# Graph attention with an adjacency bias: the sync engine's transfers put on a new timetable

## The diff under test

The sync engine's list is put in another order, and some pieces move. Each stacked row of k and q becomes a call of its own with its own slot (`K_ROWS_AT`, `Q_ROWS_AT`, `Q_SECOND_AT`), one to three rows in a slot, in place of four rows at once; two rows of q's second half are issued after the next group has begun. In a unit's slot the adjacency load now comes first. The stores of split k and q are issued three slots after their piece ends, in place of one; weight loads, reloads of x and the stores of y two slots after, in place of one (the last item's stores of y stay at one). The load of the heads for the output projection is parted from the load of the residual x: the heads are asked for four units ahead and wait for the projection two tiles before to have been computed; the residual is asked for one unit ahead, with the wait for y's store that both had, three units ahead. The pieces of a batch item from the second group on, and the statistics of x, all start four units earlier, and two pieces of the first item are one unit narrower. What is computed, and the number and size of transfers, stay as they are.

```diff
@@ -40,7 +40,6 @@
 PAIR = 2 * HPG
 NP = U // PAIR
 LEAF = 128
-OUT_AHEAD = 3
 DEEP = 4
 ADJ_AHEAD = 2
 RAWS = 2
@@ -83,20 +82,20 @@
 def schedule():
 
     kqz = (4, 4, 4, 1, 4, 1)
-    pieces = pieces_of(0, V, run(0, 2, 2, 2, 2)) + pieces_of(1, KQZ, run(8, 3, 3, 3, 1, 3, 1))
+    pieces = pieces_of(0, V, run(0, 2, 2, 2, 2)) + pieces_of(1, KQZ, run(8, 2, 3, 3, 1, 2, 1))
     for b in range(B):
         at = b * U
-        pieces += pieces_of(b * G + 2, KQZ, run(at + 24, *kqz)) + pieces_of(b * VH + 1, V, run(at + 42, 3, 3, 3, 3))
-        pieces += pieces_of(b * G + 3, KQZ, run(at + 54, *kqz))
+        pieces += pieces_of(b * G + 2, KQZ, run(at + 20, *kqz)) + pieces_of(b * VH + 1, V, run(at + 38, 3, 3, 3, 3))
+        pieces += pieces_of(b * G + 3, KQZ, run(at + 50, *kqz))
         if b + 1 < B:
-            pieces += pieces_of(b + 1, LN, [(at + 72 + 4 * t,) for t in range(NT)])
-            pieces += pieces_of((b + 1) * G, KQZ, run(at + 104, *kqz)) + pieces_of((b + 1) * VH, V, run(at + 122, 3, 3, 3, 3))
-            pieces += pieces_of((b + 1) * G + 1, KQZ, run(at + 134, *kqz))
+            pieces += pieces_of(b + 1, LN, [(at + 68 + 4 * t,) for t in range(NT)])
+            pieces += pieces_of((b + 1) * G, KQZ, run(at + 100, *kqz)) + pieces_of((b + 1) * VH, V, run(at + 118, 3, 3, 3, 3))
+            pieces += pieces_of((b + 1) * G + 1, KQZ, run(at + 130, *kqz))
         else:
             pieces += pieces_of(b, OUT, run(at + 110, 3, 3) + run(at + 118, 3, 3) + run(at + 126, 2) + run(at + 130, 1) +
                                 run(at + 133, 1, 1))
         if b:
-            pieces += pieces_of(b - 1, OUT, [range(at + 73 + 4 * t, at + 76 + 4 * t) for t in range(NT)])
+            pieces += pieces_of(b - 1, OUT, [range(at + 69 + 4 * t, at + 72 + 4 * t) for t in range(NT)])
     pieces.sort()
     assert all(p[0][-1] < q[0][0] for p, q in zip(pieces, pieces[1:]))
     return [((), kind, 0, i) for kind, i in LN + KQZ] + pieces
@@ -104,10 +103,12 @@
 
 PIECES = schedule()
 NUMBER = {piece[1:]: n for n, piece in enumerate(PIECES)}
-STACK_K, STACK_Q = (18, 2, 2, 18), (21, 18, 18, 22)
+K_ROWS_AT = ((18, 18, 18, 22), (6, 10, 14, 18), (6, 10, 14, 18), (14, 18, 18, 22))
+Q_ROWS_AT = ((22, 22, 26, 26), (18, 18, 22, 22), (18, 18, 22, 22), (22, 22, 26, 26))
+Q_SECOND_AT = (UPG - 2, UPG - 2, UPG + 2, UPG + 2)
 SPLIT = ("k", "q", "ln")
 ROWS4 = P // HD
-STATS, STATS_STEP = 35, 4
+STATS, STATS_STEP = 31, 4
 STATS_END = STATS + STATS_STEP * NT
 DIRECT = PRODUCTS_ALL - NP // 2
 END_LOADS = UNITS - UPG + 10
@@ -300,23 +301,20 @@
                 else:
                     sp.dma_start(q_split[:, :, cols], qf[:].bitcast(F32)).then_inc(s_qdr, 16)
 
-            def stack_k(g):
+            def stack_k(g, r):
 
                 sp.wait_ge(s_kdr, 16 * 2 * (g + 1))
-                for r in range(ROWS4):
-                    sp.dma_start(k_stack[r * HD:(r + 1) * HD, g % 2].bitcast(F32),
-                                 k_split[:, r % 2, :].rearrange("(h d) n -> d h n", d=HD)).then_inc(s_kst, 16)
-
-            def stack_q(g, half):
+                sp.dma_start(k_stack[r * HD:(r + 1) * HD, g % 2].bitcast(F32),
+                             k_split[:, r % 2, :].rearrange("(h d) n -> d h n", d=HD)).then_inc(s_kst, 16)
+
+            def stack_q(g, half, r):
 
                 cols = slice(half * HALF, (half + 1) * HALF)
                 if g:
                     sp.wait_ge(s_qk, (g - 1) * UPG + (half + 1) * UPG // 2)
                 sp.wait_ge(s_qdr, 16 * (2 * g + half + 1))
-                for r in range(ROWS4):
-                    sp.dma_start(q_stack[r * HD:(r + 1) * HD, :, cols].bitcast(F32),
-                                 q_split[:, r // 2, cols].rearrange("(h d) n -> d h n", d=HD)
-                                 ).then_inc(s_qst[half], 16)
+                sp.dma_start(q_stack[r * HD:(r + 1) * HD, :, cols].bitcast(F32),
+                             q_split[:, r // 2, cols].rearrange("(h d) n -> d h n", d=HD)).then_inc(s_qst[half], 16)
 
             def load_x(b, t):
                 sp.dma_start(x_ln[:, t % 2, :], x[b, t * P:(t + 1) * P, :]).then_inc(s_x[t % 2], 16)
@@ -345,18 +343,21 @@
                 sp.dma_start(o_split[n // NP % 2, :, n // 4 % G, :, cols].rearrange("s p n -> p s n"),
                              o_hl[:].bitcast(F32)).then_inc(s_ost, 16)
 
-            def load_out_inputs(b, t):
+            def load_heads(b, t):
 
                 rows = slice(t * P, (t + 1) * P)
-
-                if b or t >= 2:
-                    sp.wait_ge(s_y[t % 2], 16 * ((b * NT + t) // 2))
-                sp.dma_start(x_res[:, t % 2, :], x[b, rows, :]).then_inc(s_xr[t % 2], 16)
-
+                if (b, t) >= (0, 2):
+                    sp.wait_ge(s_piece, NUMBER["out", b - (t < 2), (t - 2) % NT] + 1)
                 sp.wait_ge(s_ost, 16 * (b * NP + (G - 1) * 4 + t // 2 + 1))
                 for part in (HI, LO):
                     sp.dma_start(o_in[:, t % 2, part].bitcast(F32), o_split[b % 2, part, :, :, rows].rearrange("g p n -> p g n")
                                  ).then_inc(s_oin[t % 2], 16)
+
+            def load_residual(b, t):
+
+                if b or t >= 2:
+                    sp.wait_ge(s_y[t % 2], 16 * ((b * NT + t) // 2))
+                sp.dma_start(x_res[:, t % 2, :], x[b, t * P:(t + 1) * P, :]).then_inc(s_xr[t % 2], 16)
 
             def load_end():
 
@@ -376,26 +377,33 @@
                     sp.wait_ge(s_y[t % 2], 16 * ((B - 1) * (NT // 2) + t // 2 - 1))
                 sp.dma_start(x_end[t % 4], x[B - 1, t * P:(t + 1) * P, :]).then_inc(s_xend[t % 4], 16)
 
-            def after_piece(n, kind, g, i):
-
-                if kind == "ln" and i + 2 < NT:
-                    sp.wait_ge(s_piece, n + 1)
-                    load_x(g, i + 2)
-                if kind in ("k", "q"):
-                    if g:
-                        sp.wait_ge(s_kst if kind == "k" else s_qst[i], 16 * ROWS4 * g)
-                    sp.wait_ge(s_lo, splits_before(n + 1))
-                    store_half(kind, i)
+            def store_split(n, kind, g, i):
+
+                if g:
+                    sp.wait_ge(s_kst if kind == "k" else s_qst[i], 16 * ROWS4 * g)
+                sp.wait_ge(s_lo, splits_before(n + 1))
+                store_half(kind, i)
+
+            def next_weights(n, kind, g, i):
+
                 if kind in QK_WEIGHTS and i == 1 and g + 1 < B * G:
                     sp.wait_ge(s_piece, n + 1)
                     load_weights(QK_WEIGHTS.index(kind), g + 1)
                 if kind == "v" and i == NT // TPV - 1 and g + 1 < B * VH:
                     sp.wait_ge(s_piece, n + 1)
                     load_v_weights(g + 1)
-                if kind == "out":
-                    sp.wait_ge(s_evac, n + 1)
-                    done = x_res[:, i % 2, :] if g + 1 < B else x_end[i % 4]
-                    sp.dma_start(y[g, i * P:(i + 1) * P, :], done).then_inc(s_y[i % 2], 16)
+
+            def next_x(n, kind, b, t):
+
+                if kind == "ln" and t + 2 < NT:
+                    sp.wait_ge(s_piece, n + 1)
+                    load_x(b, t + 2)
+
+            def store_y(n, b, t):
+
+                sp.wait_ge(s_evac, n + 1)
+                done = x_res[:, t % 2, :] if b + 1 < B else x_end[t % 4]
+                sp.dma_start(y[b, t * P:(t + 1) * P, :], done).then_inc(s_y[t % 2], 16)
 
             load_x(0, 0)
             load_x(0, 1)
@@ -414,44 +422,59 @@
                     load_v_weights(0)
                     load_adj(0)
                     load_adj(1)
-                after_piece(n, kind, g, i)
-                if kind == "q":
-                    stack_q(0, i)
-                elif (kind, i) == ("k", 1):
-                    stack_k(0)
-
-            for u in range(UNITS + TAIL):
+                next_x(n, kind, g, i)
+                if kind in QK_WEIGHTS:
+                    store_split(n, kind, g, i)
+                    next_weights(n, kind, g, i)
+                for r in range(ROWS4):
+                    if kind == "q":
+                        stack_q(0, i, r)
+                    elif (kind, i) == ("k", 1):
+                        stack_k(0, r)
+
+            for u in range(UNITS + TAIL + 1):
                 g, s = divmod(u, UPG)
                 b, ub = divmod(u, U)
-                for n, kind, x_of, i in finished_at(u - 1):
-                    after_piece(n, kind, x_of, i)
                 if u % HPG == LEAD and u // HPG + 2 < TILES:
                     load_adj(u // HPG + 2)
-                if g + 1 < B * G:
-                    if s == STACK_Q[g % G]:
-                        stack_q(g + 1, 0)
-                    if s == STACK_K[g % G]:
-                        stack_k(g + 1)
-                    if s == UPG - 1:
-                        stack_q(g + 1, 1)
+                for n, kind, x_of, i in finished_at(u - 3):
+                    if kind in QK_WEIGHTS:
+                        store_split(n, kind, x_of, i)
+                for r in range(ROWS4):
```

(26 more changed lines are left out.)

## What the kernel has to compute

```python
# x: (8, 1024, 512), adj: (8, 1024, 1024), W*: (512, 512), all float32
h = jnp.maximum(_layernorm(x, axis=-1), 0.0)
x = x + _L0_gnn_ref(h, adj, adj, L0_gnn_Wq, L0_gnn_Wk, L0_gnn_Wv, L0_gnn_Wo)

def _L0_gnn_ref(x, spatial_encoding, edge_encoding, Wq, Wk, Wv, Wo):
    B, N, D = x.shape
    H = NUM_HEADS   # 16
    hd = D // H     # 32
    scale = D ** (-0.5)
    q = split_heads(x @ Wq.T)
    k = split_heads(x @ Wk.T)
    v = split_heads(x @ Wv.T)
    bias = (spatial_encoding + edge_encoding)[:, None]
    a = jnp.einsum('bhnd,bhmd->bhnm', q, k) * scale + bias
    row_nonzero = jnp.any(a != 0, axis=-1, keepdims=True)
    a = jnp.where(row_nonzero, a, -jnp.inf)
    p = jax.nn.softmax(a, axis=-1)
    p = jnp.where(jnp.isnan(p), 0.0, p)
    o = jnp.einsum('bhnm,bhmd->bhnd', p, v)
    o = o.transpose(0, 2, 1, 3).reshape(B, N, D)
    return o @ Wo.T
```

## Where the time went without the edit

| | |
|---|---|
| median of 3 runs | 2948.39 us (2946.57 to 2948.81) |
| the profiled execution | 2958.7 us, span 2956.9 us |
| PE busy | 2790.8 us (94%) |
| VectorE, ScalarE, GpSimd busy | 2151.5 us (73%), 1969.1 us (67%), 745.3 us (25%) |
| DMA | 530.32 MB, mean 179 GB/s, queue q1 62.9% of 16 engines |
| mean granted TensorE clock | 0.968 |
| chain that ended last | PE 77%, DMA 12%, DVE 6%, SP's queue 2% |

### One profiled run, no edit

One profiled execution on the slowest core, in us unless ns is written; L12 is line 12 of the kernel. 1 busy time (PEld: TensorE's weight loads), 2 busy tenths in 40 slices (PEclk: granted clock), 3 DMA queues, 4 the chain that ended last, 5 costly groups with the idle time before them and its releaser, 6 DMA issues.

```text
span 2956.9 us, 60277 instructions
## 1 busy us (share of the span) xinstructions
PE 2790.8 (94%) x23360; PEld 2252.9 (76%) x23360; DVE 2151.5 (73%) x4165; ACT 1969.1 (67%) x3537; POOL 745.3 (25%) x1078
## 2 busy tenths in 40 slices
PE   4799999999999999998999989999899999999998
PEld 3678777877878778787787878878778777878776
DVE  2477877777777777786777768778677777777775
ACT  2467876766766667676676667667677666767664
POOL 4221323122231222312223122332223222231100
PEclk7899999999999999999999999999999999999999
DMA  7485665676566756658458576486664876656562
GB/s 253 137 218 164 172 172 154 188 212 174 158 175 186 214 158 178 191 163 239 144 164 213 169 213 173 144 228 172 204 172 144 218 204 181 169 157 172 168 184 73
DMA packets 280474, 530.32 MB, mean 179 GB/s; under 512 B 21632, under 2 KB 119936, under 8 KB 278144
## 3 DMA queue, kind: packets, MB, share of 16 engines
q1 hardware_dynamic: 280192, 526.47, 62.9%
HBM read 404.75 MB, written 121.63 MB: 178 GB/s over the span
## 4 chain that ended last, share of the span: by engine, by line
PE 77%; DMA 12%; DVE 6%; SPq 2%; issue 2%; POOL 1%; ACT 1%; POOLq 0%; DVEq 0%
PE ps L604 25%; PE ps L619 14%; PE ps L594 13%; PE ps L648 11%; PE ps L657 6%; PE ps L681 5%; DMA o_in<-o_split 5%; DMA adj_sb<-in_adj 5%; DVE prob L793 3%; DVE probT L803 2%; PE ps L664 1%; SPq L317 1%; DMA x_ln<-in_x 1%; PE ps L629 1%; DMA q_split<-qf 1%
## 5 line engine op out<-in xcount | busy, mean ns | idle before, releaser
L793 DVE CUSTOM_DVE_ANT_0 prob<-ps,adj_sb 128x1024 f32<-128x1024 f32 x1024 | 1249.2, 1222 | 404.3 <-PE ps L594 343.0
L724 ACT ACTIVATE prob<-prob,neg_max 128x1024 f32<-128x1024 f32 x1024 | 1180.6, 1153 | 233.7 <-DVE neg_max L793 228.8
L604 PE MATMUL ps<-ident,prob 128*128 128x128 f32 x8192 | 1100.1, 277 | 50.3 <-DVE probT L803 44.6
L604 PEld LDWEIGHTS ps<-ident,prob 128*128 128x128 f32 x8192 | 961.8, 142 | 226.5 <-DVE probT L803 60.3
L803 DVE COPY probT<-ps 128x512 f32<-128x512 f32 x1024 | 703.6, 687 | 307.5 <-PE ps L619 182.0
L733 ACT COPY probT<-ps 128x512 f32<-128x512 f32 x1024 | 598.7, 585 | 468.3 <-PE ps L604 375.7
L594 PE MATMUL ps<-k_stack,q_stack 128*128 128x512 f32 x2048 | 672.7, 410 | 17.6 <-DMA q_stack<-q_split 17.1
L619 PE MATMUL ps<-probT,v_sb 128*32 128x256 f32 x8192 | 468.6, 381 | 0.0
L648 PE MATMUL ps<-hT_hi,w_proj 128*128 128x512 f32 x1024 | 449.7, 443 | 2.5 <-ACT raw L750 1.6
L594 PEld LDWEIGHTS ps<-k_stack,q_stack 128*128 128x128 f32 x2048 | 362.0, 193 | 73.6 <-issue 17.1
L619 PEld LDWEIGHTS ps<-probT,v_sb 128*32 128x32 f32 x8192 | 253.1, 110 | 200.2 <-issue 46.4
(11 more groups left out here) (70 smaller groups left out, 1827.3 us busy)
## 6 DMA issues: line engine op xcount, KB each, us to landing
adj_sb<-in_adj SPq DMA_DIRECT2D x256, 512.0 KB, 5.6
k_stack<-k_split SPq DMA_DIRECT2D x128, 512.0 KB, 10.8
q_stack<-q_split SPq DMA_DIRECT2D x256, 256.0 KB, 6.8
x_ln<-in_x SPq DMA_DIRECT2D x132, 256.0 KB, 4.1
w_proj<-w_split SPq DMA_DIRECT2D x64, 512.0 KB, 5.6
k_split<-kf SPq DMA_DIRECT2D x64, 512.0 KB, 3.6
q_split<-qf SPq DMA_DIRECT2D x64, 512.0 KB, 6.6
o_split<-o_hl SPq DMA_DIRECT2D x120, 256.0 KB, 5.9
```

The costliest lines, as they stand in the source:

```text
L604: mm = pe.transpose(ps[:, 4 + half, c * P:(c + 1) * P], prob[:, u % DEEP, (4 * half + c) * P:(4 * half + c + 1) * P], ident[:])
L724: act.activation(prob[:, u % DEEP, :], prob[:, u % DEEP, :], ACT.Exp, bias=neg_max[:, n % 2, u % PAIR:u % PAIR + 1], scale=-1.0, accum_out ...
L793: dve.tensor_tensor_reduce(prob[:, u % DEEP, :], ps[:, 2 * (u % 2):2 * (u % 2) + 2, :].rearrange("p h m -> p (h m)"), adj_sb[:, tile % 2, ...
```

## On the chip

Faster: a run takes 4.2% less time than it did.

The kernel after took 2825.01 us (median of 4 runs, 2824.34 to 2826.76), the kernel before 2948.21 us: ratio 0.9578, 95% interval 0.9565 to 0.9591. That is 123 us or 4.2% less.

A forecast was written before the change was run, and what follows sets the result against it. The prediction took TensorE to bound the kernel where the change acts. From 2948 us it took 73 us of waits and 27 us of clock, giving 2848 us, with 2795 to 2915 us as range.

The forecast's parts named there:

- 73 us of waits: TensorE's waits for late transfers: about two thirds of 109.7 us expected to go, some 73 us.
- 27 us of clock: TensorE's clock over seven output-projection stretches: of some 45 us estimated lost, 27 us back, as shorter idle gaps hold it up.
- TensorE bounds, a stall there is lost time, and the slower clock adds to it: Where the change acts, TensorE has no slack between stalls: busy 117 of 117 us at clock 1.00 in one stretch.
- 109.7 us of waits: TensorE's waits: 49.0 us for heads, 44.6 for VectorE's half of the turned probabilities, 16.1 for a normalised x tile.
- The late loads come of the bursts of four stacked rows: Heads and adjacency loads, 13.57 and 16.88 us in one case each, were issued close to bursts of 512 or 256 KB rows.
- The adjacency load ahead of its slot's other transfers, the stores reached later: In the sync engine's list: adjacency goes first, stores are reached when their waits should be over; no size of its own.
- Asking for the heads one unit earlier and without the residual's wait: Heads load for the output projection: an earlier request as part of ending late transfers; no size of its own.
- The rival: Each of 256 adjacency loads queues behind a row, costing 0.4 us: about 2955 us; chance of slower 0.08.

## Looking back

### Why the forecast of the time held, and where its steps missed

The main cause of the 123 us: the loads of the heads (what the output projection multiplies) and of adjacency no longer land too late for TensorE. Its waits for the heads went from 49.0 us to none, those for VectorE's copies, which a late adjacency tile holds up, from 44.6 to 8.8 us, and with them went the slow clock behind each wait: the same 23,360 matmuls kept TensorE busy for 53.2 us less.

One part of the change brings nearly all of it by itself: the new order of the sync engine's list. With that order alone (adjacency first in its slot, the stores of split k and q three slots after their piece, other follow-ups two) and the four rows still issued at once, the pieces and the heads' load as before, the kernel took 2832.84 us, a ratio of 0.9601 (0.9579 to 0.9623) against 0.9578 for the whole change. In the kernel before, the list stood 931.3 us in front of stores of k and q that GpSimd had not split yet, and what stood behind such a wait came out in one lump: at the place that was looked at, after 9 us of nothing, 4 MB within 6.5 us, and the adjacency load behind that took 16.88 us. With the order alone the list stood 304.1 us there, the same transfers at the same place went out over 17.4 in place of 6.6 us, and no adjacency load of the kernel took more than 13.7 us (17.2 before). The Trainium skill, "DMA: Bandwidth & Descriptors", has both halves: "any semaphore wait happens on the issuing sequencer before dispatch" (section "Anatomy of one DMA — SWDGE (gpsimd) path"), and on each DMA engine descriptors are consumed in ring order (section "Queues, rings and completion order"). This trace fits both, for transfers that the sync engine issues, by the 9 us gap and the 16.88 us.

The order is enough, but it is not the only way. The whole change with the old order put back took 2843.5 us, 105 us less than the kernel before, though its list stood 900.3 us in front of those stores. So the sum of these waits does not set the time: with rows one by one, early heads and early pieces, little that TensorE needs comes late behind them (VectorE waited 19.8 us for adjacency, 50.8 before). That each single stall comes and goes by the lump behind a wait is argued from the one place shown.

The forecast was 2848 us, with 2795 to 2915 us as range, by a sum of 73 us of waits and 27 us of clock; 2825 us was measured. The path was right and both terms were too small. That the time held although the part it leaned on was the wrong one is in part luck: the sum priced the stalls as a whole, whichever part of the change ends them. Point by point:

- *TensorE bounds, a stall there is lost time, and the slower clock adds to it.* Right. Idle time of TensorE fell by 81.1 us, its busy time by 53.2 us with the same matmuls, and the profiled span by their sum, 134.3 us.
- *Two thirds of 109.7 us of waits go, some 73 us.* The term was too small and one piece of it was wrong. The wait for the heads went altogether (49.0 to 0), that for VectorE's copies fell from 44.6 to 8.8 us: 84.8 us together. The 8.8 us that stayed are short waits, none of them adjacency's, as VectorE no longer waits for a tile. The 16.1 us for normalised x tiles did not move: all six of those waits lie in the first 130 us, ahead of the part of the list that the change reorders, and should have been left out of the 109.7 us.
- *The clock gives back 27 of 45 us.* Mis-sized. The loss by the clock was 0.032 x 2956.9 = 95 us before (mean granted clock 0.968) and 0.012 x 2822.6 = 34 us after (0.988): 61 us back. The sum counted only the seven projection stretches; the adjacency stalls had a slow stretch behind each of them too (a granted clock of 0.68 in the 5 us after one). And the stalls behind which the clock was low are gone: of the 34 us that are left, some 33 lie in the first 130 us (granted clock 0.75), and from there on the granted clock is 1.00, where it was 0.98.
- *The late loads come of the bursts of four stacked rows, and issuing the rows one or two at a time takes these apart.* This step failed. The late loads did stand close behind such bursts, but rows one by one alone gave 2939.03 us, a ratio of 0.9967 (0.9953 to 0.9981), and putting the rows back together in the finished kernel cost 9 us. Spread rows did take the adjacency stall away (44.6 to 11.8 us), but q rows then came late themselves (42 us of new waits) with the pieces at their old slots, and 27.9 us of the heads' stall stayed.
- *The adjacency load ahead of its slot's other transfers, the stores reached later.* Named as one part among several, without a price or a look at the list's own waits; it is the part that is enough alone, with 2832.84 us.
- *Asking for the heads one unit earlier and without the residual's wait.* Right, and worth much when alone: in the kernel before it took the heads' wait from 49.0 to 7.5 us and the time to 2882.69 us, 66 us less. In the finished kernel it is nearly spare: without it the heads' wait is 7.2 us and the time 2833.47 us, a ratio of 0.96 (0.9579 to 0.9622).
- *The rival, each adjacency load queueing behind a row and landing 0.4 us late, for some 2955 us.* It did not come. The median landing of an adjacency load fell from 5.6 to 4.4 us, the longest from 17.2 to 9.8 us, and VectorE no longer waits for one. (256 loads of 0.4 us are 102 us, which on 2848 us make 2950, not 2955.)

The parts don't add up: alone, in the kernel before, the order gives some 118 us, the early heads 66, the rows one by one 9 and the early pieces 5, together far more than 123. They cure the same stalls. Early heads and the order each mend the heads' stall; the rows and the order each mend adjacency's. The early pieces alone halve adjacency's and raise the heads' wait (49.0 to 79.5 us).

Not settled: which half of the order does it, the adjacency load first in its slot or the stores and other follow-ups some slots later. They were not tried apart. Nor were the early pieces undone alone in the finished kernel.

### What to carry to other kernels

Where one engine issues all transfers in order, look at what its queue waits for, and at what stands behind each wait, before looking at bandwidth. Here the list stood 931 us in front of stores whose data were not ready, and loads that could have gone stood behind them; putting a load whose buffer is free ahead of such a store, and giving each store the slots that its producer needs, was enough for 4.0 of the 4.2%. The sum of such waits is no price, though: with 900 us of them left, the kernel with the rest of the change was 105 us faster than before. Test parts of such a change alone as well as undone: each of the three parts that were undone (rows, order, heads) cost at most 18 us here, and only the runs with one part alone showed that one of them is enough.

### What the runs showed that was not expected

A stall on TensorE cost more than half as much again in clock: some 85 us of waits gone, nearly all of it in 21 stalls of 2 to 6 us, brought 53 us less of busy time for the same matmuls. Four rows of 512 KB at once did little harm with the rest of the change in place: the kernel with them at once was 9 us slower than the kernel after, with the landing of a stacked k row at a median of 10.7 in place of 8.1 us. And a list that stood still for 900 us cost little once early heads, early pieces and rows one by one were there: putting the old order back lost 18 us.
